# A decoder layer with routed experts: SyncE waits for the last output transfers, and GpSimd drains once ahead of the last expert's additions

### What does this kernel compute?

```python
def _L0_ffn_ref(x, Ws, bs, W1, b1, W2, b2):
    ...
    route_prob = jax.nn.softmax(xf @ Ws + bs, axis=-1).T
    route_vals, routes = jax.lax.top_k(route_prob, k)
    xin = xf[routes]
    h = jax.nn.gelu(jnp.einsum('ekd,edf->ekf', xin, W1) + b1[:, None, :])
    out = jnp.einsum('ekf,efd->ekd', h, W2) + b2[:, None, :]
    out = out * route_vals[..., None]
    final = jnp.zeros((N, D), dtype=x.dtype).at[routes.reshape(-1)].add(out.reshape(-1, D))
    ...
x = x + _L0_attn_ref(_layernorm(x, axis=-1), ...)
x = x + _L0_xattn_ref(_layernorm(x, axis=-1), ...)
x = x + _L0_ffn_ref(_layernorm(x, axis=-1), ...)
```

### Which lines change?

The wait for all additions moves from GpSimd's program to the end of SyncE's. Ahead of the first addition of the last expert GpSimd waits for the additions of the experts before (a wait that it already had behind `y_ready`), and then executes a drain, before it waits for `y_ready`.

```diff
@@ sp_part4
                 sp.wait_ge(down_full, NH * (e - PLACES + 1))
                 load_W2(sp, e)
 
+            sp.wait_ge(added, 16 * NH * E)
+
@@ pool_part4
                     for h in range(NH):
+                        if e == E - 1 and h == 0:
+                            wait(pool, added, 16 * NH * e)
+                            g.drain()
                         pool.wait_ge(y_ready, NH * e + h + 1)
                         if h == 0:
                             wait(pool, added, 16 * NH * e)
                         g.indirect_dma_start(out_flat, bass.IndirectOffsetOnAxis(ap=idx[:, e, h:h + 1], axis=0),
                                              ybuf[:, h], None, bounds_check=last_row, oob_is_err=True,
                                              compute_op=ALU.add).then_inc(added, 16)
-            pool.wait_ge(added, 16 * NH * E)
```

### What did one profiled run look like?

The page is one execution under the profiler, slowest core; times in us unless marked ns, Lnnn a source line. Parts: engine busy times, 40 slices in busy tenths (PEclk is TensorE's granted clock), DMA queues, the critical chain, the costliest instruction groups (busy, mean ns, idle before and its releaser), DMA issues.

```text
span 349.9 us, 6269 instructions
## 1 busy us (share of the span) xinstructions
PE 314.1 (90%) x2227; PEld 278.9 (80%) x2227; DVE 287.7 (82%) x661; ACT 190.3 (54%) x378; POOL 204.3 (58%) x260
## 2 busy tenths in 40 slices
PE   7989999998899999999999992158999999999991
PEld 7877787765689999999999881158999998999990
DVE  2889899988779888888887878678798999999960
ACT  1676665448746455666656645780426736742230
POOL 2778798843474558878888665703264624653232
PEclk9999999999999999999999995559999999999998
DMA  7970000000000306316043336301367957621222
GB/s 244 373 262 1 3 0 0 2 2 1 0 2 15 138 27 200 93 59 194 18 150 90 122 122 219 128 1 32 92 207 193 254 161 206 155 30 32 30 32 30
DMA packets 24046, 34.27 MB, mean 98 GB/s; under 512 B 1784, under 2 KB 20560, under 8 KB 23888
## 3 DMA queue, kind: packets, MB, share of 16 engines
q1 hardware_dynamic: 20112, 29.36, 25.5%
q0 software_dynamic: 3072, 4.20, 6.9%
q10 hardware_dynamic: 832, 0.32, 0.4%
HBM read 27.58 MB, written 6.29 MB: 97 GB/s over the span
## 4 chain that ended last, share of the span: by engine, by line
PE 67%; DVE 18%; POOL 6%; ACT 3%; issue 3%; DMA 1%; DVEq 0%; POOLq 0%; ACTq 0%
PE bank L986 9%; PE bank L988 8%; PE bank L987 8%; PE bank L1797 6%; PE q_banks L986 4%; PE q_banks L988 4%; PE q_banks L987 4%; PE bank L1026 4%; PE bank L1798 3%; DVE flags_all L1531 2%; PE bank L806 2%; PE q_banks L751 2%; PE bank L769 2%; POOL acc L422 1%; PE bank L1735 1%
## 5 line engine op out<-in xcount | busy, mean ns | idle before, releaser
L1871 POOL DMA_INDIRECT out_x<-ybuf,idx x16 | 26.6, 1660 | 45.8 <-DVE ybuf L1895 43.6
L1797 PE MATMUL bank<-W,h_hi 128*128 128x512 f32 x112 | 40.7, 405 | 0.1
L986 PE MATMUL bank<-H,PT_hi 128*128 128x256 f32 x128 | 36.5, 285 | 0.3
L988 PE MATMUL bank<-H,PT_lo 128*128 128x256 f32 x128 | 36.2, 283 | 0.0
L987 PE MATMUL bank<-H,PT_hi 128*128 128x256 f32 x128 | 36.2, 283 | 0.0
L1188 ACT ACTIVATE prob<-prob 128x1024 f32<-128x1024 f32 x16 | 16.9, 1059 | 35.3 <-DVE prob L1368 35.3
L1850 POOL DMA_INDIRECT xg<-xn_rows,idx x16 | 20.8, 1300 | 25.0 <-DVE idx L1928 21.0
L1827 ACT ACTIVATE hbuf<-bank,b_cols 128x256 f32<-128x256 f32 x32 | 13.4, 471 | 37.2 <-PE bank L988 37.2
L1798 PE MATMUL bank<-W,h_lo 128*128 128x256 f32 x112 | 31.4, 280 | 0.0
L1230 POOL TENSOR_TENSOR prob<-prob,rsum 128x1024 f32<-128x1024 f32 (+1 forms) x16 | 28.7, 1797 | 1.6 <-DVE rsum L1345 1.5
L986 PEld LDWEIGHTS bank<-H,PT_hi 128*128 128x128 f32 x128 | 24.5, 191 | 1.4 <-issue 0.7
(11 more groups left out here) (302 smaller groups left out, 1097.9 us busy)
## 6 DMA issues: line engine op xcount, KB each, us to landing
W_raw<-in_L_ffn_W SPq DMA_DIRECT2D x8, 1024.0 KB, 5.4
W_in<-in_L_ffn_W SPq DMA_DIRECT2D x8, 1024.0 KB, 6.4
X<-in_x SPq DMA_DIRECT2D x4, 512.0 KB, 6.5
xn_rows<-xn SPq DMA_DIRECT2D x16, 128.0 KB, 1.8
out_x<-X SPq DMA_DIRECT2D x4, 512.0 KB, 3.7
Wq<-in_L_xattn_Wq SPq DMA_DIRECT2D x1, 1024.0 KB, 11.0
Wk<-in_L_xattn_Wk SPq DMA_DIRECT2D x1, 1024.0 KB, 13.5
Wv<-in_L_xattn_Wv SPq DMA_DIRECT2D x1, 1024.0 KB, 14.8
```

What stands on the lines that cost most here:

```text
L986: t.matmul(out_ps, hi, rhs_hi, start=first, stop=False)
L988: return t.matmul(out_ps, lo, rhs_hi, start=False, stop=last_one)
L1797: t.matmul(v3(banks[6 + h][:], 2), h_hi[:, f, hs], W2[:, f, :, p], start=f == 0, stop=False)
L1871: g.indirect_dma_start(out_flat, bass.IndirectOffsetOnAxis(ap=idx[:, e, h:h + 1], axis=0), ybuf[:, h], None, bounds_check=last_row, oob_is ...
```

### What were the times without the change?

| What | us |
|---|---|
| Time of the three runs | 352.69, 352.72, 355.69 |
| Span of the profiled execution, first to last instruction | 349.9 |
| TensorE busy | 314.1 (90%) |
| VectorE busy | 287.7 (82%) |
| GpSimd busy | 204.3 (58%) |
| 16 additions to the output, issue on GpSimd, in all | 26.6 |

### What was predicted before the run?

The prediction let only the program's end change, behind a chain through TensorE and VectorE up to the last output transfer: 352.72 - 1.6 = 351.1 us, range 349.8 to 352.9 us.

### Faster or slower?

New time over old: 0.9907, so faster.

The changed kernel takes 349.42 us where the kernel before takes 352.71 us (medians). The ratio is 0.9907 with a 95% interval of 0.9877 to 0.9936: 3.3 us less, and just outside the range of 349.8 to 352.9 us. The two intervals overlap widely; between them they put the gain at 1.5 to 4.3 us. One of the six executions of the changed kernel took 628.74 us and is left out of the ratio; nothing on record says why.

The account below looks back on a forecast made before the run.

Parts of the forecast that it names:

- The stretch of 3.15 us between the last landing and the end of the span.: Program's end, landing at 346.75 to 349.9: no engine shows work; whatever GpSimd has to finish lies in these 3.15 us.
- My estimate is that about half is GpSimd's: 1.6 us less.: Program's end: about half of the 3.15 us is GpSimd's closing work, the meeting of engines stays; 1.6 us gained.
- No row shows how much of the 3.15 us is GpSimd's own closing work: Program's end: the split of 3.15 us between GpSimd's closing work and the meeting of all engines was called unknown.
- the same sum: Whole kernel: time before minus the gain at the end, 352.72 - 1.6 = 351.1 us.
- If all 2.25 us are hidden it is 350.5.: Last output transfer, 344.50 to 346.75: GpSimd, freed by SyncE's wait, runs 2.25 us of closing work beside it; 350.5 us.
- that purpose of the hand drain: Ahead of the last expert's additions: the hand drain is meant to take accumulated work out of the closing one.
- If the closing work has to await the transfers in flight, nothing is gained.: Program's end: closing work that must await transfers in flight gains nothing, and the time is 352.7 us.
- The hand drain fits its gap: Before the last expert's first addition: transfers land by 336.88, addition starts at 340.15; a drain within 3.27 us costs nothing.
- The way to a slower time: Last expert's additions: a 6 us hand drain delays the second to 344.74, giving 354.5 us; slower by over 1%: 0.04.
- about 4.5 us: Last expert's additions: the second waits 1.25 us more for VectorE, so drains up to about 4.5 us stay off path.
- the prediction's own distance of 1.86 us: Last expert's two additions: with a late first one, the second starts some 1.86 us behind it.

Follow-up runs that it names:

- the first comparison: The whole change against the kernel before: 349.42 us against 352.71 us, ratio 0.9907 (0.9877 to 0.9936).
- the second: The whole change measured again, beside the kernel before and the hand drain at expert 4 on one chip: 349.66 us, ratio 0.9927 (0.9897 to 0.9957).

### Why was the prediction wrong?

The main cause: GpSimd's drain at the end of its program took 2.68 us behind the landing of the last output transfer, because it cleared up behind 32 indirect transfers at once (16 gathers and 16 additions). What is done in that time no row shows; its length went by the transfers issued since the drain before. The drain put in by hand ahead of the last expert's additions did this for 30 of them in 2.51 us, in a gap where GpSimd had nothing else to do, and with the wait for the landing left on GpSimd the closing drain then took 0.21 us. With the hand drain alone the kernel took 349.43 us against 352.51, which the times don't separate from the whole change (349.42 against 352.71).

**The stretch of 3.15 us between the last landing and the end of the span.** The prediction found it and called it the place of the gain. This holds: the end now stands 0.45 us behind the landing, and what comes ahead of the last issue moved by 0.2 us only.

**"My estimate is that about half is GpSimd's: 1.6 us less."** This is the step that failed: the size of GpSimd's share of the 3.15 us, guessed at half. The closing drain alone was 2.68 of the 3.15 us, and it was to be had from the trace of before: the timeline leaves drains out, but the view of the line that encloses the program's block lists GpSimd's drain with 2677 ns from 347.0 us on. So the sentence "No row shows how much of the 3.15 us is GpSimd's own closing work" is true of the rows that the prediction went by, and not of the trace. With 2.70 us for the estimated 1.6 (6.95 us from the last issue to the end before, 4.25 after) the same sum gives 350.0 us; the first comparison came out at 349.42, the second at 349.66. A gain of 2.70 us lies inside the interval of either comparison (2.3 to 4.3 us and 1.5 to 3.6 us), so the rest isn't told apart from the spread between executions: of the two profiled executions of the changed kernel one starts its last issue at 342.75 us and the other at 344.00.

**"If all 2.25 us are hidden it is 350.5."** The 2.25 us are those from the end of the last issue to its landing, and this bound took running beside that transfer for the only way to gain. Moving the last wait to SyncE without the hand drain does work that way, and brought 352.51 - 350.48 = 2.0 us by the medians (about 1.5 us by the rows of the end). But the drain by hand hides nothing behind the last transfer: it takes 2.47 us out of the closing drain, before the last two transfers are even issued. The prediction named that purpose of the hand drain and gave it no term.

**"If the closing work has to await the transfers in flight, nothing is gained."** The condition is met, the consequence is not. Drains put right behind the additions of four experts ended 0.3 to 0.4 us behind the last landing, even where that came 7.7 us after the issue's start. But part of the clearing goes on meanwhile. With the last wait on SyncE, no hand drain and 32 transfers to clear, the closing drain ended 1.4 us behind the landing, where all 2.68 us had stood behind it. Why about half stays behind wasn't tried.

**The hand drain fits its gap, the wait for VectorE ahead of the last expert's first addition.** Right: it ran from 336.8 to 339.3, and that addition started at 340.05, behind VectorE's write, which ended at 339.67. The way to a slower time needed a drain of 6 us; it took 2.51. The limit of "about 4.5 us" for a drain that costs nothing was too high: it took all 1.25 us between the last two issues for free, though 0.30 us stand between two issues that wait for no data, so by the prediction's own distance of 1.86 us from one start to the next it is 342.95 - 1.86 - 336.88 = 4.2 us. Nothing hung on it.

### What carries over to other kernels?

Where GpSimd has issued many indirect transfers, look for its drain at the end of the program in the view of the line that encloses the block: here it cost time behind the last landing in proportion to the transfers since the drain before. A drain by hand, put late into a gap of GpSimd when all earlier transfers have landed, took that cost off the end; the later it stood, the less was left (0.21 us behind two transfers, 0.87 us behind ten). Moving the last wait to another engine helped by itself only in part (2.0 us of about 3 by the medians), and beside such a drain hardly (0.3 us by the rows).

### What did the runs show of the hardware?

A drain of GpSimd with everything landed took 40 ns behind no transfer, 209 ns behind two, 868 ns behind ten, 2512 ns behind 30 and 2675 to 2677 ns behind 32, gathers and additions of 128 rows each. That is 0.040 us and 0.0824 us per transfer (worked out from the ends, 2.677 and 0.040 us; the others meet it within 0.005 us). GpSimd's arithmetic adds nothing that shows: the drains behind two and ten transfers had none before them since the drain by hand, those behind 30 and 32 had all of the program's, and one rate fits them all. Whether the cost goes by transfers or by rows these runs can't tell, as every transfer moves 128 rows.

In the Trainium skill the page "VectorE: DVE Perf Modes", section "The DRAIN you can't avoid", tells apart VectorE's own drains from those that come with the runtime's code ahead of and behind a kernel, about 12 ns each on all five engines. The drains at the end of this program stand under a line of the kernel, and no run here shows whether they are the ones meant. By that figure they can't be passed over in any case: SyncE's took 7 ns after the change, but GpSimd's took 2677 ns before it.

A drain with transfers in flight lasted until they had landed, and ended later behind the last landing the more there was to clear: 0.05 to 0.2 us with two transfers since the drain before, 0.3 to 0.4 us with six to eight, 0.9 us with 22 and 1.4 us with 32.

The row of an addition ends long before its transfer does: the last one's row ends at 344.30 us, and it lands at 346.55. By the Trainium skill, page "Perfetto Trace Analysis", section "DMA Instruction — SWDGE (GPSIMD)", such a row ends when the last descriptor is written and not when the data have moved. The trace agrees in that the landing comes 2.25 us behind the row's end; descriptors it doesn't show.
